# A post-norm decoder layer on one core: the second norm's rows on GpSimd, four reciprocals and one group's token norm in other places of VectorE's queue

## The chip, the cores and the metric

The kernel runs on one core of a Trainium2 chip. A core has five engines with queues of their own: TensorE (matrix products and transposes, into the eight banks of PSUM), VectorE, ScalarE, GpSimd and SyncE (here it only issues DMAs). Each engine takes its instructions in the order in which they are written, and the engines wait for each other through semaphores only. An instruction that waits holds everything behind it on its engine.

The metric is the time of one execution on the device in microseconds, as the median of several executions. For the kernel before it is 237.04 us.

## What is computed

A decoder layer on 8 sequences of 128 tokens with 128 channels, in float32:

```python
x = _layernorm(x + _L0_attn_ref(x, gamma, beta, Wq, Wk, Wv, Wo), axis=-1)
x = _layernorm(x + _L0_xattn_ref(ctx_2048, x, b, itok), axis=-1)
x = _layernorm(x + _L0_ffn_ref(x, router_w, gate_w, up_w, down_w), axis=-1)

def _layernorm(x, axis=-1, eps=1e-05):
    m = jnp.mean(x, axis=axis, keepdims=True)
    v = jnp.var(x, axis=axis, keepdims=True)
    return (x - m) / jnp.sqrt(v + eps)
```

The self-attention first norms its input (with gamma and beta), then has 16 heads of 64 channels with a softmax over the 128 tokens of a sequence. The cross attention has 16 heads of 8 channels over 128 context rows, with a bias per key and a mask from `itok`. The feed-forward part has 8 experts of 256 hidden units, of which a router picks two per token; all eight are computed and weighted.

## The kernel before

**Tiling.** Tokens lie on the 128 partitions. `b` (0 to 7) is a block of 128 tokens; two of them are a group (`grp`, 0 to 3). In self-attention a *unit* `n` (0 to 31) is four heads of work on 128x512 scores; two units are a *stage*. One loop, `for n in range(STEPS)`, is written out for each engine, and step `n` holds unit `n` and what other parts are due by tables and small functions: `X2_STEP(b)`, `PXS_STEP(b)`, `MX_STEP(b)` and others for the cross attention, and from step 33 on one expert per step. Nothing but these tables and the order of the code in a step sets the order on an engine.

**A unit.** TensorE writes scores for two units of a stage (L1094). VectorE takes the negated maxima of one unit, `NMX` (L854). ScalarE takes the exponentials `EX` and their sums `SUM` (L658). VectorE takes the reciprocals `RCP` of the sums (L961), GpSimd multiplies `EX` by them (L523), TensorE transposes the result (L1050), and VectorE copies it out as `PTs` (L915). The scores of stage `k` wait for the exponentials of unit `2k-2`, because they reuse its bank. In this kernel the reciprocal of unit `n` stands late in step `n`, behind the copies of that step, and waits there for ScalarE's exponentials of the same unit.

**Tokens.** `token_norm(grp)` (L746) writes the two normalised blocks of a group, `XHAT`, in step `NORM_STEP[grp]`. It needs `RS`, a power that GpSimd takes (L456). TensorE transposes `XHAT` (`xt`), VectorE scales it into `XTF` (L754), ScalarE rounds it to `XTh` and VectorE takes the rest, `XTl` (L760). The projections of the group read both (L1075 to L1079).

**The second norm.** The result of the cross attention of block `b` is added to `X1` and becomes `Y2` (L922 or L986). VectorE takes its mean and variance (`TMV`, `TVE`). One to two steps later, in step `X2_STEP(b) - 1`, GpSimd takes the power `TRS` (L505), and at the end of VectorE's step the row `X2 = (Y2 - mean) * TRS` follows (L980). These steps are 28, 30, 36, 38, 44, 46, 52 and 54. TensorE transposes `X2` in the next step. `Y2`, `TMV`, `TVE` and `TRS` have two buffers each, by `b % 2`.

Other names that the prediction uses: `X1` (L863) is the first norm's row; L832 takes the maxima of the cross attention's scores; `MR` (L848) is what is left of these maxima after rounding; `WVl` (L470) is the low part of the weights of the values, made on GpSimd.

Of the kernel before, what the change touches and what calls it, by code (L numbers as in the profile page):

```python
# [10 lines left out]
ALU = mybir.AluOpType  # L11
# [5 lines left out]
B = 8  # L17
# [5 lines left out]
NU = B * UB  # L23
# [38 lines left out]
X2_STEP = lambda b: PXS_STEP(b) + 3  # L62
# [27 lines left out]
    return [k - 1, k] if n % 4 == 2 and 0 <= k < NS else []  # L90


NORM_STEP = (None, 1, 7, 10)
SETUP = {3: [("xt", 1)], 8: [("xt", 2)], 14: [("xt", 3)]}


# [57 lines left out]
def decoder_layer(nc, x_in, ctx_keys, ctx_values, seq_len, gamma, beta, wq, wk, wv, wo, key_bias, router_w, gate_w, up_w,  # L154
                  down_w, out):
    stack = ExitStack()
    with stack:
# [7 lines left out]
        def at(name, kb, shape, dt=F32):  # L165
            n = SIZE[dt]
            for size in shape[1:]:
                n *= size
            assert kb * KB + n <= ARENA, name
            return nc.alloc_sbuf_tensor_at(name, shape, dt, offset=base + int(kb * KB))  # L170

        def shelf(kb, end):
# [14 lines left out]
        X2 = at("X2", 0, [P, B, D])  # L187
# [60 lines left out]
        Y2 = put("Y2", [P, 2, D])  # L248
# [4 lines left out]
        HALF = put("HALF", [P, B])  # L253
        NMX = put("NMX", [P, 4, HU])
        SUM = put("SUM", [P, 4, HU])
        RCP = put("RCP", [P, 4, HU])
# [9 lines left out]
        TMV = put("TMV", [P, 2, 2])  # L266
        TVE = put("TVE", [P, 2])
        TRS = put("TRS", [P, 2])
# [37 lines left out]
            exp_done sum_recip p_norm v_full v_done pt_full pt_done pv_full o_done pj_full y_added var_y rstd_y x_normed  # L306
            kt_done qt_full qh_done q_read qt_done rows_ready rows_out fixed_rows
            sx_full maxx_done mt_full mxh_done mxr_done mt_done st_full e32_done px_full
            px_read ot_full num_done var_ready rstd_ready x2_normed x2t_full x2h_done x2l_done rw_split
            router_full router_read route_exp weights_ready vparts_ready wh_done wl_done wd_in  # L310
            g_full u_full tanh_done gated hu_done dn_full y_read y_acc last_var last_rstd out_ready stored""".split()
        s = {n: sem(n) for n in names}
# [126 lines left out]
        def _(pool):  # L439
            g = nc.gpsimd  # L440
# [47 lines left out]
            for n in range(STEPS):  # L488
# [12 lines left out]
                for b in range(B):  # L501
                    if X2_STEP(b) - 1 == n:

                        pool.wait_ge(s["var_ready"], b + 1)
                        g.tensor_tensor(TRS[:, b % 2:b % 2 + 1], TVE[:, b % 2:b % 2 + 1], HALF[:, 0:1],  # L505
                                        ALU.pow).then_inc(s["rstd_ready"], 1)
                for b in range(B):
                    if MX_STEP(b) == n:

# [206 lines left out]
        def _(dve):  # L716
            v = nc.vector
            chain = [0]

            def mark(ins):  # L720

                chain[0] += 1
                ins.then_inc(s["dve_link"], 1)

            def link(ins):

                mark(ins)
                dve.wait_ge(s["dve_link"], chain[0])

            def token_stats(i, bs):  # L730

                dve.wait_ge(x_in_sem[min(i, 1)], 16)
                for b in bs:
                    ins = v.bn_stats(BST[:, b, :], X[:, b, :])
                link(ins)
                for b in bs:
                    ins = v.bn_aggr(BMV[:, b, :], BST[:, b, :])
                link(ins)
                c = slice(bs[0], bs[-1] + 1)
                v.tensor_scalar(VE[:, c], BMV[:, c, 1], EPS, None, ALU.add).then_inc(s["stats_x"], 1)  # L740

            def token_norm(grp):

                dve.wait_ge(s["rstd_x"], min(grp, 2) + 1)
                for b in range(GB * grp, GB * grp + GB):
                    v.tensor_scalar(XHAT[:, b, :], X[:, b, :], BMV[:, b, 0:1], RS[:, b:b + 1], ALU.subtract,  # L746
                                    ALU.mult).then_inc(s["xhat_done"], 1)
# [67 lines left out]
            def first_norm_stats(grp):  # L815
# [7 lines left out]
                link(ins)  # L823
                v.tensor_scalar(YVE[:, :], YMV[:, :, 1], EPS, None, ALU.add).then_inc(s["var_y"], 1)

            def scores_max(x):

                b, u = divmod(x, UB)
                if u == 0 and b >= 2:
                    dve.wait_ge(s["mt_full"], b - 1)  # L830
                dve.wait_ge(s["sx_full"], x + 1)
                v.tensor_reduce(NMX2[:, b % 2, HU * u:HU * u + HU],  # L832
                                shared("sx", x)[:, :].rearrange("q (h k) -> q h k", h=HU),
                                axis=AX_X, op=ALU.max, negate=True).then_inc(s["maxx_done"], 1)
# [16 lines left out]
            for n in range(STEPS):  # L851
                if n < NU:
                    dve.wait_ge(s["s_full"], n // 2 + 1)
                    v.tensor_reduce(NMX[:, n % 4, :], bank[S_BANK[n % 3]][:, :].rearrange("q (h k) -> q h k", h=HU),  # L854
                                    axis=AX_X, op=ALU.max, negate=True).then_inc(s["max_done"], 1)
                if n == 0:
                    token_stats(1, range(GB, 2 * GB))
                for grp in range(NG):
# [8 lines left out]
                for x in xs[:1]:  # L867
                    scores_max(x)
# [49 lines left out]
                for b in range(B):  # L918
                    if PXS_STEP(b) + 1 == n and n < F0:

                        dve.wait_ge(s["num_done"], b + 1)
                        link(v.tensor_tensor(Y2[:, b % 2, :].rearrange("q (h d) -> q h d", h=H),  # L922
                                             NUM[:, :].rearrange("q (h d) -> q h d", h=H),
                                             X1[:, b, :].rearrange("q (d h) -> q h d", h=H), ALU.add))
                        link(v.bn_stats(TST[:, :], Y2[:, b % 2, :]))
                        link(v.bn_aggr(TMV[:, b % 2, :], TST[:, :]))
                        v.tensor_scalar(TVE[:, b % 2:b % 2 + 1], TMV[:, b % 2, 1:2], EPS, None, ALU.add).then_inc(s["var_ready"], 1)
# [3 lines left out]
                for x in xs[1:]:  # L931
                    scores_max(x)
# [23 lines left out]
                for grp in range(1, NG):  # L956
                    if NORM_STEP[grp] == n:
                        token_norm(grp)
                if n < NU:
                    dve.wait_ge(s["exp_done"], n + 1)  # L960
                    v.reciprocal(RCP[:, n % 4, :], SUM[:, n % 4, :]).then_inc(s["sum_recip"], 1)  # L961
                if n == 4:
                    token_stats(2, range(2 * GB, B))
                for p in range(2 * NG):
# [9 lines left out]
                        if p == 2 * NG - 1:  # L974
                            first_norm_stats(grp)
                for b in range(B):
                    if X2_STEP(b) - 1 == n:

                        dve.wait_ge(s["rstd_ready"], b + 1)
                        v.tensor_scalar(X2[:, b, :], Y2[:, b % 2, :], TMV[:, b % 2, 0:1], TRS[:, b % 2:b % 2 + 1],  # L980
                                        ALU.subtract, ALU.mult).then_inc(s["x2_normed"], 1)
                for b in range(B):
                    if PXS_STEP(b) + 1 == n and n >= F0:

                        dve.wait_ge(s["num_done"], b + 1)
                        link(v.tensor_tensor(Y2[:, b % 2, :].rearrange("q (h d) -> q h d", h=H),  # L986
                                             NUM[:, :].rearrange("q (h d) -> q h d", h=H),
                                             X1[:, b, :].rearrange("q (d h) -> q h d", h=H), ALU.add))
                        link(v.bn_stats(TST[:, :], Y2[:, b % 2, :]))
                        link(v.bn_aggr(TMV[:, b % 2, :], TST[:, :]))  # L990
                        v.tensor_scalar(TVE[:, b % 2:b % 2 + 1], TMV[:, b % 2, 1:2], EPS, None, ALU.add).then_inc(s["var_ready"], 1)
# [341 lines left out]
```

## Time and profile before

| | us |
|---|---|
| plain runs, median of 3 (lowest, highest) | 237.04 (236.82, 237.06) |
| the profiled execution | 236.23 |
| its span, first to last instruction | 234.4 |
| TensorE busy | 219.3 |
| VectorE busy | 180.8 |
| ScalarE busy | 135.0 |
| GpSimd busy | 109.0 |

All views below are of the profiled execution, with times from the start of its span. A name like "L854" is a line of the kernel before. In the views, PE is TensorE, DVE is VectorE, ACT is ScalarE, POOL is GpSimd. Buffer numbers and digits at the end of names are left out there, so `X2` and `X1` both read `X`, and `Y2` reads `Y`. An engine's next row can start up to a tenth of a microsecond before the last one ends, since the end of a row is the time at which its result has been written.

### The profile page before, as it was taken

The numbers are of one execution on the slowest core, as the hardware profiler recorded it, in microseconds if no ns is written. First come the engines' busy times: TensorE is split into PE (matmuls) and PEld (weight loads), VectorE is DVE, ScalarE is ACT, GpSimd is POOL, SyncE is SP. The second block draws the span as 40 slices with busy tenths as digits, with TensorE's granted clock in tenths as the row PEclk, the third lists the DMA queues.
The fourth block names the chain that finished last, engine by engine and source line by source line (L and its number), as shares of the span: only waits on it lengthen the run. The fifth ranks groups of instructions, "written<-read, shape, count | busy, mean of one in ns | idle before, by whom it ended". The sixth has DMA issues, their size and how long they took to land.

```text
span 234.4 us, 6468 instructions
## 1 busy us (share of the span) xinstructions
PE 219.3 (94%) x2360; PEld 204.5 (87%) x2360; DVE 180.8 (77%) x474; ACT 135.0 (58%) x465; POOL 109.0 (46%) x159
## 2 busy tenths in 40 slices
PE   8798899999999899999798999999999999999991
PEld 7688789989999799889578899999999999999991
DVE  2488788888777995569994989967899478859865
ACT  3478667577674757975447434477445664544540
POOL 2476688676954486424463013732134323422431
PEclk9999999999999999999999999999999999999997
DMA  5996030438640016030033040430000000000010
GB/s 147 338 416 268 3 102 3 116 72 250 185 133 3 0 41 167 7 91 17 0 106 103 4 108 0 113 99 3 0 3 26 5 3 0 24 3 0 0 28 22
DMA packets 18040, 17.61 MB, mean 75 GB/s; under 512 B 3310, under 2 KB 16120, under 8 KB 17336
## 3 DMA queue, kind: packets, MB, share of 16 engines
q1 hardware_dynamic: 17144, 16.66, 23.6%
q10 hardware_dynamic: 864, 0.53, 0.9%
q8 instruction: 19, 0.31, 0.6%
q14 instruction: 13, 0.11, 0.2%
HBM read 11.69 MB, written 5.25 MB: 72 GB/s over the span
## 4 chain that ended last, share of the span: by engine, by line
PE 63%; DVE 21%; issue 5%; ACT 5%; DMA 2%; POOL 2%; SPq 1%; POOLq 0%; DVEq 0%; ACTq 0%
PE bank L1289 9%; PE bank L1044 7%; PE bank L1045 6%; PE bank L1046 6%; PE bank L1050 6%; PE bank L1120 6%; PE bank L1094 5%; PE bank L1133 5%; DVE NMX L854 4%; DVE NMX L832 3%; ACT EX L658 3%; PE bank L1263 3%; PE bank L1075 2%; PE bank L1189 2%; PE bank L1079 2%
## 5 line engine op out<-in xcount | busy, mean ns | idle before, releaser
L658 ACT ACTIVATE EX<-bank,NMX 128x128 f32<-128x128 f32 x128 | 45.9, 373 | 35.4 <-DVE NMX L854 35.3
L523 POOL TENSOR_TENSOR EX<-EX,RCP 128x512 f32<-128x512 f32 x32 | 33.3, 1043 | 25.3 <-DVE RCP L961 24.9
L636 ACT ACTIVATE SG<-bank 128x512 f32<-128x512 f32 x32 | 19.1, 597 | 36.0 <-PE bank L1046 36.0
L1289 PE MATMUL bank<-WD,HT 128*128 128x128 f32 x256 | 34.5, 278 | 0.3 <-DVE HT L908 0.3
L888 DVE SCALAR_TENSOR_TENSOR SG<-SG,bank 128x512 f32<-128x512 f32 x32 | 21.9, 683 | 14.8 <-ACT SG L636 14.7
L1289 PEld LDWEIGHTS bank<-WD,HT 128*128 128x128 f32 x256 | 31.2, 192 | 0.9 <-issue 0.9
L534 POOL TENSOR_TENSOR Z<-WY,Z 128x256 f32<-128x256 f32 x26 | 19.0, 730 | 26.5 <-ACT WY L651 26.5
L915 DVE COPY PTs<-bank 128x512 f32<-128x512 f32 x32 | 22.0, 687 | 8.8 <-PE bank L1050 8.6
L658 ACT ACTIVATION_READ_ACCUMULATOR EX<-bank,NMX 128x1 f32 x128 | 27.0, 211 | 0.0
L832 DVE TENSOR_REDUCE NMX<-bank 128x4 f32<-128x512 f32 x32 | 21.8, 681 | 2.2 <-PE bank L1177 2.2
L854 DVE TENSOR_REDUCE NMX<-bank 128x4 f32<-128x512 f32 x32 | 21.3, 666 | 1.3 <-PE bank L1094 1.3
L903 DVE TENSOR_TENSOR HT<-bank,SG 128x512 f32<-128x512 f32 x31 | 21.3, 688 | 1.1
L1094 PE MATMUL bank<-Ks,Qs 64*128 64x128 f32 x256 | 18.6, 284 | 2.6 <-ACT EX L658 1.6
L1044 PE MATMUL bank<-X2Th,WGh 128*128 128x256 f32 x64 | 20.6, 323 | 0.0
L1050 PE MATMUL bank<-ID,EX 128*128 128x128 f32 x128 | 20.0, 279 | 0.2 <-POOL EX L523 0.2
L1094 PEld LDWEIGHTS bank<-Ks,Qs 64*128 64x128 f32 x256 | 15.7, 187 | 4.9 <-issue 2.6
L1044 PE MATMUL bank<-X2Th,WUh 128*128 128x256 f32 x64 | 19.6, 306 | 0.2 <-DVE SG L888 0.2
L651 ACT ACTIVATE WY<-bank,WT 128x128 f32<-128x128 f32 x60 | 18.5, 362 | 0.7 <-DVE WT L813 0.7
L1045 PE MATMUL bank<-X2Tl,WUh 128*128 128x256 f32 x64 | 18.1, 282 | 0.0
L1046 PE MATMUL bank<-X2Th,WUl 128*128 128x256 f32 x64 | 18.0, 282 | 0.0
L1046 PE MATMUL bank<-X2Th,WGl 128*128 128x256 f32 x64 | 18.0, 281 | 0.0
L1045 PE MATMUL bank<-X2Tl,WGh 128*128 128x256 f32 x64 | 18.0, 281 | 0.0
(167 smaller groups left out, 591.4 us busy)
## 6 DMA issues: line engine op xcount, KB each, us to landing
k_rows<-KT SPq DMA_DIRECT2D x12, 192.0 KB, 3.5
KP<-k_rows SPq DMA_DIRECT2D x4, 576.0 KB
q_rows<-QT SPq DMA_DIRECT2D x12, 192.0 KB, 2.5
QP<-q_rows SPq DMA_DIRECT2D x8, 288.0 KB
RAWG<-in_L_ffn_gate_w SPq DMA_DIRECT2D x1, 1024.0 KB, 9.5
RAWU<-in_L_ffn_up_w SPq DMA_DIRECT2D x1, 1024.0 KB, 11.4
WD<-in_L_ffn_down_w SPq DMA_DIRECT2D x1, 1024.0 KB, 10.6
WV<-in_L_attn_Wv SPq DMA_DIRECT2D x1, 512.0 KB, 6.9
```

The lines of the kernel that those rows point to most:

```text
L523: g.tensor_tensor(e, e, RCP[:, n % 4, :, None].broadcast_to([P, HU, P]), ALU.mult).then_inc(s["p_norm"], 1)
L658: ins = a.activation(EX[:, n % 3, j * P:(j + 1) * P], bank[S_BANK[n % 3]][:, j * P:(j + 1) * P], ACT.Exp, bias=NMX[:, n % 4, j:j + 1], acc ...
L832: v.tensor_reduce(NMX2[:, b % 2, HU * u:HU * u + HU], shared("sx", x)[:, :].rearrange("q (h k) -> q h k", h=HU), axis=AX_X, op=ALU.max, ne ...
L854: v.tensor_reduce(NMX[:, n % 4, :], bank[S_BANK[n % 3]][:, :].rearrange("q (h k) -> q h k", h=HU), axis=AX_X, op=ALU.max, negate=True).the ...
L888: v.scalar_tensor_tensor(gated, gated, 1.0, g_bank(f)[:, :], ALU.add, ALU.mult).then_inc(s["gated"], 1)
L915: v.tensor_copy(PTs[:, k % 4, :], shared("pt", k)[:, :]).then_inc(s["pt_done"], 1)
L1044: mm(out_ap, ah, bh, start=True, stop=False)
L1045: mm(out_ap, ah, bl, start=False, stop=False)
L1046: return mm(out_ap, al, bh, start=False, stop=True)
L1050: ins = turn(to[:, j * P:(j + 1) * P], src(j), ID[:, :])
L1094: ins = mm(bank[S_BANK[(2 * k + j) % 3]][:, at_], Qs[r, k % 2, c, q], Ks[r, k % 2, c, q], start=True, stop=True)
L1289: ins = mm(to[:, h2 * D:(h2 + 1) * D], HT[:, f % 2, i, h2 * P:(h2 + 1) * P], WD[:, e, i, :], start=i == 0, stop=i == 1)
```

## The change

Three things are done.

1. The row `X2` of the second norm moves from VectorE (end of the step) to GpSimd, right behind the power `TRS` of the same block, in the same step. Behind the power GpSimd waits for its own semaphore. The semaphore `rstd_ready` goes. Since `Y2` is now read by GpSimd, VectorE waits for `x2_normed` of block `b - 2` before it writes `Y2` of block `b`.
2. The reciprocals of units 0 to 3 move from the end of their own step to behind the maximum of the next step. From unit 4 on they stand where they stood; step 4 has two of them, those of units 3 and 4.
3. `token_norm(1)`, the second group's `XHAT`, moves from the end of step 1 to the end of step 0.

```diff
-NORM_STEP = (None, 1, 7, 10)
+NORM_STEP = (None, 0, 7, 10)
+EARLY = 4
...
                         pool.wait_ge(s["var_ready"], b + 1)
-                        g.tensor_tensor(TRS[:, b % 2:b % 2 + 1], TVE[:, b % 2:b % 2 + 1], HALF[:, 0:1],
-                                        ALU.pow).then_inc(s["rstd_ready"], 1)
+                        link(g.tensor_tensor(TRS[:, b % 2:b % 2 + 1], TVE[:, b % 2:b % 2 + 1], HALF[:, 0:1], ALU.pow))
+                        g.tensor_scalar(X2[:, b, :], Y2[:, b % 2, :], TMV[:, b % 2, 0:1], TRS[:, b % 2:b % 2 + 1],
+                                        ALU.subtract, ALU.mult).then_inc(s["x2_normed"], 1)
...
+            def sums_recip(n):
+                dve.wait_ge(s["exp_done"], n + 1)
+                v.reciprocal(RCP[:, n % 4, :], SUM[:, n % 4, :]).then_inc(s["sum_recip"], 1)
+
...
+                if 0 < n <= EARLY:
+                    sums_recip(n - 1)
                 if n == 0:
                     token_stats(1, range(GB, 2 * GB))
...
                         dve.wait_ge(s["num_done"], b + 1)
+                        if b >= 2:
+                            dve.wait_ge(s["x2_normed"], b - 1)
...
-                if n < NU:
-                    dve.wait_ge(s["exp_done"], n + 1)
-                    v.reciprocal(RCP[:, n % 4, :], SUM[:, n % 4, :]).then_inc(s["sum_recip"], 1)
+                if EARLY <= n < NU:
+                    sums_recip(n)
...
-                for b in range(B):
-                    if X2_STEP(b) - 1 == n:
-
-                        dve.wait_ge(s["rstd_ready"], b + 1)
-                        v.tensor_scalar(X2[:, b, :], Y2[:, b % 2, :], TMV[:, b % 2, 0:1], TRS[:, b % 2:b % 2 + 1],
-                                        ALU.subtract, ALU.mult).then_inc(s["x2_normed"], 1)
```

The added wait on `x2_normed` stands at both places that write `Y2`.

The order on VectorE from the copy of `Ks` in step 0 to the copy of `PTs` in step 2, before and after (in these rows each name has the number of its tensor behind it, and a bank its own):

```order
L771 COPY Ks_78<-bank7 128x512
L961 RECIPROCAL RCP_118<-SUM_117 128x4
L854 TENSOR_REDUCE NMX_116<-bank3 128x4
L746 TENSOR_SCALAR XHAT_58<-X_49,BMV_120,RS_122 128x128 x2
L961 RECIPROCAL RCP_118<-SUM_117 128x4
L854 TENSOR_REDUCE NMX_116<-bank6 128x4
L771 COPY Ks_78<-bank1 128x512
```

```order
L773 COPY Ks_78<-bank7 128x512
L748 TENSOR_SCALAR XHAT_58<-X_49,BMV_120,RS_122 128x128 x2
L860 TENSOR_REDUCE NMX_116<-bank3 128x4
L830 RECIPROCAL RCP_118<-SUM_117 128x4
L860 TENSOR_REDUCE NMX_116<-bank6 128x4
L830 RECIPROCAL RCP_118<-SUM_117 128x4
L773 COPY Ks_78<-bank1 128x512
```

The pair `XHAT` has gone ahead of the maximum of unit 1, and each reciprocal from in front of a maximum to behind it.

VectorE again, from the second `PTs` in step 3 to `XTl` in step 4, before and after:

```order
L915 COPY PTs_105<-bank1 128x512
L953 CAST RWh_133<-RW_132 128x8
L955 TENSOR_TENSOR RWl_134<-RW_132,RWh_133 128x8
L961 RECIPROCAL RCP_118<-SUM_117 128x4
L854 TENSOR_REDUCE NMX_116<-bank3 128x4
L771 COPY Ks_78<-bank4 128x512
L760 TENSOR_TENSOR XTl_54<-XTF_59,XTh_53 128x256
```

```order
L923 COPY PTs_105<-bank1 128x512
L963 CAST RWh_133<-RW_132 128x8
L965 TENSOR_TENSOR RWl_134<-RW_132,RWh_133 128x8
L860 TENSOR_REDUCE NMX_116<-bank3 128x4
L830 RECIPROCAL RCP_118<-SUM_117 128x4
L773 COPY Ks_78<-bank4 128x512
L762 TENSOR_TENSOR XTl_54<-XTF_59,XTh_53 128x256
```

The reciprocal of unit 3 now stands behind the maximum of unit 4; the rest is as it was.

GpSimd in steps 28 and 29, before and after:

```order
L500 TENSOR_TENSOR YRS_126<-YVE_125,HALF_115 128x2
L505 TENSOR_TENSOR TRS_130<-TVE_129,HALF_115 128x1
L523 TENSOR_TENSOR EX_106<-EX_106,RCP_118 128x512
L511 CAST MXT_65<-MR_66 16x128
L512 TENSOR_TENSOR MXT_65<-MR_66,MXT_65 16x128
```

```order
L501 TENSOR_TENSOR YRS_126<-YVE_125,HALF_115 128x2
L506 TENSOR_TENSOR TRS_130<-TVE_129,HALF_115 128x1
L507 TENSOR_SCALAR X2_50<-Y2_110,TMV_128,TRS_130 128x128
L525 TENSOR_TENSOR EX_106<-EX_106,RCP_118 128x512
L513 CAST MXT_65<-MR_66 16x128
L514 TENSOR_TENSOR MXT_65<-MR_66,MXT_65 16x128
```

`X2` now stands between the power and the multiplication of `EX`; on VectorE it stood between the reciprocal of unit 28 and the maximum of unit 29, and has gone from there.

## Rows read from the trace of the kernel before

**Rows 1.** The page's first part: busy time, share and instructions of each engine.

```profile
PE 219.3 (94%) x2360; PEld 204.5 (87%) x2360; DVE 180.8 (77%) x474; ACT 135.0 (58%) x465; POOL 109.0 (46%) x159
```

**Rows 2.** Waits of TensorE from 124 us on: total us, times, longest.

```profile
PE bank L1044 <- DVE MR L848: 0.7, 1, 0.7
...
PE bank L1263 <- DMA QP<-MXT: 0.3, 1, 0.3
```

**Rows 3.** Timeline, TensorE: start, duration, row, then idle time before and its releaser.

```profile
19.94 1.16 PE L1094 MATMUL bank<-Ks,Qs 64*128 64x128 f32 x16 [0.72 <-ACT EX L658]
...
24.46 0.39 PE L1079 MATMUL bank<-XTl,WQh 128*128 128x256 f32 x1 [0.66 <-DVE XTl L760]
```

**Rows 4.** Timeline, VectorE, steps 1 to 4.

```profile
14.77 0.66 DVE L854 TENSOR_REDUCE NMX<-bank 128x4 f32<-128x512 f32 x1
15.35 2.25 DVE L746 TENSOR_SCALAR XHAT<-X,BMV,RS 128x128 f32<-128x128 f32 x2
...
22.53 0.17 DVE L955 TENSOR_TENSOR RWl<-RW,RWh 128x8 fp32r<-128x8 f32 x1
...
23.99 0.42 DVE L760 TENSOR_TENSOR XTl<-XTF,XTh 128x256 fp32r<-128x256 f32 x1
```

**Rows 5.** Timeline, GpSimd, the same steps.

```profile
13.57 0.70 POOL L456 TENSOR_TENSOR RS<-VE,HALF 128x2 f32<-128x2 f32 x1 [0.69 <-DVE VE L740]
15.24 1.28 POOL L470 TENSOR_TENSOR WVl<-WV,WVh 128x512 fp32r<-128x512 f32 x1 [0.96 <-ACT WVh L595]
16.47 1.04 POOL L523 TENSOR_TENSOR EX<-EX,RCP 128x512 f32<-128x512 f32 x1
...
22.98 1.04 POOL L523 TENSOR_TENSOR EX<-EX,RCP 128x512 f32<-128x512 f32 x1 [0.61 <-DVE RCP L961]
```

**Rows 6.** Timeline, ScalarE: the end of unit 1 and the start of unit 2.

```profile
17.23 0.23 ACT L658 ACTIVATION_READ_ACCUMULATOR EX<-bank,NMX 128x1 f32 x1
18.29 0.37 ACT L658 ACTIVATE EX<-bank,NMX 128x128 f32<-128x128 f32 x1 [0.83 <-DVE NMX L854]
```

**Rows 7.** All `XHAT` rows: smallest, median and largest ns, first and last start.

```profile
L746 DVE TENSOR_SCALAR XHAT<-X,BMV,RS x8: 336/345/1253, 5.7 to 44.7; 128x128 f32<-128x128 f32 x8
```

**Rows 8.** Timeline, GpSimd and VectorE: a later `XTl` and what ran beside it.

```profile
38.66 0.39 POOL L544 CAST KT<-CKT 128x256 bf16<-128x256 f32 x1
38.73 0.60 DVE L760 TENSOR_TENSOR XTl<-XTF,XTh 128x256 fp32r<-128x256 f32 x1
```

**Rows 9.** Groups of GpSimd by form: busy us, mean ns, idle us before.

```profile
L512 POOL TENSOR_TENSOR MXT<-MR,MXT 16x128 bf16<-16x128 f32 x8 | 3.3, 419 | 0.6
...
L478 POOL TENSOR_SCALAR MPT<-KIX,SLF 8x128 bf16<-8x128 f32 x3 | 2.1, 708 | 0.3
```

**Rows 10.** Timeline, VectorE, steps 28 and 29.

```profile
112.18 0.17 DVE L961 RECIPROCAL RCP<-SUM 128x4 f32<-128x4 f32 x1
112.39 1.16 DVE L980 TENSOR_SCALAR X<-Y,TMV,TRS 128x128 f32<-128x128 f32 x1
...
114.58 0.68 DVE L832 TENSOR_REDUCE NMX<-bank 128x4 f32<-128x512 f32 x1
```

**Rows 11.** Timeline, GpSimd, the same steps.

```profile
111.81 0.55 POOL L505 TENSOR_TENSOR TRS<-TVE,HALF 128x1 f32<-128x1 f32 x1
112.43 1.04 POOL L523 TENSOR_TENSOR EX<-EX,RCP 128x512 f32<-128x512 f32 x1
```

**Rows 12.** Timeline, TensorE: the scores that the maximum at 114.58 reads.

```profile
113.62 0.39 PE L1177 MATMUL bank<-KP,QP 78*128 78x128 bf16 x4
```

**Rows 13.** The chain that ended last, steps 30 and 31: start, duration, engine.

```profile
121.81 0.23 DVE X L980
...
124.34 0.29 DVE MR L848
```

**Rows 14.** Timeline, TensorE and VectorE, step 36: scores and their maximum.

```profile
145.56 0.40 PE L1177 MATMUL bank<-KP,QP 78*128 78x128 bf16 x4
...
146.00 0.69 DVE L832 TENSOR_REDUCE NMX<-bank 128x4 f32<-128x512 f32 x1
```

## What I expect of the change

> **What bounds the kernel now.** I read the first part of the page, then TensorE's waits, then the chain that ended last, and then the timelines of the engines in the two stretches where that chain leaves TensorE. TensorE is busy for 94% of the span and VectorE for 77% [rows 1]. "Busy" is modelled, so the waits are the better guide. Behind 124 us TensorE waits for only 0.7 us (for `MR` of VectorE) and 0.3 us (for a DMA of maxima) in its two longest waits [rows 2]. An edit to VectorE in the last 110 us can therefore win only a few tenths there. What can be won lies ahead of it: in the first 25 us, where TensorE stands for 0.72 us until ScalarE's exponentials are done and for 0.66 us until `XTl` is there [rows 3], and in steps 28 to 31, where the chain runs almost without a break through VectorE up to `MR` [rows 13].
>
> **First part: reciprocals and the second group's rows.** Before, VectorE normalises the second group's tokens (`XHAT`) in step 1. The two instructions start at 15.35 and take 2.25 us together [rows 4]. GpSimd is meanwhile busy with `WVl` (15.24 to 16.52) and with `EX` (16.47 to 17.51) [rows 5], and the second `XHAT` ends 0.09 us behind `EX`. So both instructions were held by GpSimd. The chain has them on it. ScalarE ends the exponentials of unit 1 at 17.46 and starts those of unit 2 at 18.29, after 0.83 us of waiting for the maximum [rows 6].
>
> After, `XHAT` stands in step 0. It waits for `RS`, which GpSimd ends at 14.27 [rows 5]. GpSimd's next instruction starts at 15.24, so nothing holds `XHAT`. At the size of an undisturbed pair (0.34 us each by the median of its eight rows [rows 7]; two overlap, and I put 0.52 us, an estimate, until the next can start) the maximum of unit 1 starts at about 14.81, against 14.77 before [rows 4]. ScalarE's unit 1 moves by 0.04 us and ends at 17.50. The maximum of unit 2 is ready long before, because no reciprocal and no `XHAT` stand ahead of it. Unit 2 starts at 17.52 instead of 18.29, which is 0.77 us earlier, and the scores for which TensorE stood move from 19.94 to 19.18. TensorE has waited 0.72 us there [rows 3], so it can take nearly all of it.
>
> This isn't yet the gain, because TensorE waits once more, for `XTl` at 24.46 [rows 3]. I go through VectorE's queue. `RWl` moves from 22.53 [rows 4] to 21.77. Now the maximum of unit 4 follows at once (21.86), and the reciprocal of unit 3 stands behind it. That maximum takes 0.58 us until the next can start, so the reciprocal runs at 22.44 and ends at 22.62. The copy of `Ks` follows (0.60 us) and `XTl` is issued at about 23.13, against 23.99 before. But GpSimd's `EX` of unit 3 starts only when that reciprocal is there. It was at 22.98 before [rows 5] and is at 22.70 now, so it runs to 23.74. Before, `XTl` was issued 0.03 us ahead of the end of `EX` and took 0.42 us. Now it is issued into the middle of it. What happens to `XTl` beside GpSimd is shown by a later one: issued at 38.73, it takes 0.60 instead of 0.42 us, and ends 0.28 us behind GpSimd's CAST (38.66 to 39.05) [rows 8]. With the same 0.28 us, `XTl` ends at 24.02 instead of 24.41. The gain is 0.39 us, and I take **0.40**. Undisturbed it would end at 23.55, a gain of 0.86.
>
> The Trainium skill (SBUF — State Buffer, Who interferes with whom) says that a VectorE instruction with two inputs in SBUF contends with a GpSimd instruction that reads SBUF, and that the one that comes second waits until the first is through. By that rule this term is near 0.40 and not 0.86; the trace agrees with it in the 0.60 us of [rows 8]. I had the term from that row alone.
>
> Behind 24.46 the chain stays on TensorE for many steps, and no load from memory is on the chain there, so the shift is carried on. The other three reciprocals move behind a maximum of about 0.6 us each. Their `EX` on GpSimd is then up to 0.35 us earlier or as before (unit 1: it starts when the exponentials end, as before), and the transposes that read it come two steps later. I cost them at nothing; the cover is those two steps, and without it each would cost up to 0.6 us.
>
> **Second part: the second norm on GpSimd.** Eight VectorE instructions go (`X2`, of the form of `XHAT`, 0.34 us alone [rows 7]), and eight on GpSimd come, each behind a power of 0.55 us. The new one isn't in the trace. From below, a two-input instruction of 128 columns takes 0.42 us; from above, GpSimd's own TENSOR_SCALAR of 128 columns takes 0.71 us [rows 9]. It is the same operation form, so I take 0.71. The VectorE wait for the power goes as well, and the waits on `x2_normed` that are added ahead of `Y2` are for a norm two tokens' blocks back, done several steps before.
>
> Where does it fall on the path?
>
> - Step 28 (`b` 0). The VectorE row took 1.16 us, beside an `EX` on GpSimd (112.43 to 113.47) [rows 10, 11]. After, the maximum of unit 29 follows the reciprocal at 112.27, and the first-norm pair `X1` (L863) is issued at 112.87. GpSimd ends the power at 112.36 [rows 11], runs `X2` from 112.44 to 113.15 and `EX` from 113.11 to 114.15. The first `X1` is ready behind `X2`, the second is held until `EX` ends and ends at 114.23. The cross maximum L832 then starts at 114.15, where it started at 114.58 [rows 10]: **0.43**. With nothing held it could gain 1.1, but the scores that it reads are ready on TensorE only at 114.01 [rows 12], which caps it at 0.55.
> - Step 30 (`b` 1). The chain has 0.23 us of it, and it leads over the last exponentials to `MR` at 124.34 [rows 13], for which TensorE waits 0.7 us [rows 2]: **0.23**. GpSimd's `X2` ends ahead of the reciprocal that the next `EX` waits for.
> - Steps 36 and 44 (`b` 2 and 4). What follows on VectorE in step 36 is a maximum of scores that TensorE ends at 145.96, and it started at 146.00 [rows 14]. So at most 0.04 us can come of it, step 44 shows the same order, and I count **0** for both. What is late next is those scores themselves.
> - `b` 3, 5, 6, 7: the chain is on TensorE. **0**.
>
> **The sum.** 0.40 + 0.43 + 0.23 = 1.06 us. The profiled execution took 236.23 (span 234.4), so its like would take 235.2. The median of the plain runs is 237.04, 0.8 above the profiled one, and from it I get **236.0 us**, 0.45% faster. About 0.2% (0.5 us) is what a measurement of this kernel can tell from no change.
>
> **The rivals.**
>
> - Nothing is held by GpSimd: `XTl` runs free (0.86) and `X1` gains up to the cap (0.55), with 0.23 for step 30. Sum 1.64, **235.4 us**. For it: the `XHAT` pair let go as soon as GpSimd ended, and the new phase of `EX` may differ by some tenths from my walk. Against it: the 0.60 us row.
> - The moved norm gives its gain back. In step 28 the `X1` pair waits out `X2` and `EX`, and L832 starts at 113.44 plus the duration of `X2`. At 1.14 us nothing is left there. Step 30 then keeps its 0.23 and the first part 0.40: **236.4 us**. If step 30 is also absorbed, 0.40 is left: 236.6. The Trainium skill (Perfetto Trace Analysis, Optimizing Scalar/DVE Operations) speaks for this one: it warns that work handed from VectorE to GpSimd may not help, since the two share a port. The trace shows such a hold in the 1.16 us of [rows 10], but without the moved row.
> - The first part doesn't come through, because one of the loads or a bank that the chain doesn't name is next at 20 to 25 us; with the second part alone 0.66 or less is left, down to nothing: **236.4 to 237.0 us**.
> - Slower. GpSimd's `X2` with its two column operands is far dearer than any row shows. The place is step 28 again: each us beyond 1.14 is a us on the path. The whole change turns at 1.14 + 0.63 = 1.77 us, and is measurably slower from about 2.2 us; at 2.5 us it gives **237.8 us**. Against it: 0.71 is the dearest row of 128 columns.
>
> **How the numbers follow.** Forecast 0.45; nothing held 0.2; given back 0.15; first part lost 0.13; slower 0.07. The first two are faster by over 0.2% nearly always, the third often and the fourth sometimes: faster 0.77, same 0.15, slower 0.08. The range must reach the free case with the spread of a median (0.2 us below 235.4) and down to a gain of one or two tenths: 235.1 to 236.9.
>
> **What would show it.** Right: the `XHAT` pair of step 0 in about 0.6 us; ScalarE without the 0.83 us ahead of unit 2; TensorE's scores at about 19.2; `XTl` lengthened to some 0.9 us with its end near 24.0; on GpSimd eight rows of about 0.7 us; one `X1` of step 29 lengthened; `MR` of step 31 earlier by about a microsecond in all. Wrong: `XHAT` again over 1 us, `X2` over 1.1 us on GpSimd, or a TensorE wait of the size of the gain that is new behind 25 us.

## The result, and the profile after

| | before | after |
|---|---|---|
| plain runs of one session, median (lowest, highest) | 236.68 (236.22, 237.36), 17 runs | 235.12 (234.69, 236.96), 17 runs |
| the profiled execution | 236.23 | 235.48 |
| its span | 234.4 | 233.7 |

The ratio is 0.994, with a 95% interval of 0.9926 to 0.9954: 1.6 us less by the medians, 1.1 to 1.75 us by the interval. Forecast was 236.0 us from a median of 237.04, that is 1.06 us less, with a range of 235.1 to 236.9; the measured 235.12 lies at its lower edge.

The first part of the page after, which answers to [rows 1]. GpSimd has 6.4 us more, VectorE 3.0 us less:

```profile
PE 219.2 (94%) x2360; PEld 204.4 (87%) x2360; DVE 177.8 (76%) x466; ACT 135.0 (58%) x465; POOL 115.4 (49%) x167
```

TensorE's waits after: total, times, longest. The first two rows are of 25 to 124 us, the last of 124 us on, which answers to [rows 2]:

```profile
PE bank L1084 <- DVE XTl L762: 1.4, 1, 1.4
PE bank L1055 <- DVE NMX L838: 1.2, 1, 1.2
...
PE bank L1268 <- DMA QP<-MXT: 0.5, 2, 0.3
```

Two things stand out. The wait for `XTl` in front of which the change put its first part has grown from 0.66 us [rows 3] to 1.4 us. And of the two waits of TensorE for the cross maximum, 1.2 to 1.3 us each, only one is left. The one that went stood in step 29 before:

```profile
115.32 0.44 PE L1050 MATMUL bank<-ID,X 128*128 128x128 f32 x2 [1.30 <-DVE NMX L832]
```

**One table for all kernels.** The gains of single profiled executions don't compare well, since each has its own start and its own luck with DMAs. So I cut each span at four points: the start of the first maximum (`NMX` of unit 0, 11.92 in the kernel before), TensorE's first product with `XTl` of the second group (24.46, [rows 3]), `MR` of step 31 (124.34, [rows 13]), and TensorE's second product of `QP` and `KP` behind it (128.91), which needs the DMA of these maxima. The last column runs from there to the last output row (232.11). "WKl" is the start of the last `WKl` row on GpSimd, which tells how late the weights had come.

| kernel | plain median | WKl | to XTl | to MR | to QP,KP | to end |
|---|---|---|---|---|---|---|
| before | 236.68 to 236.99 | 11.59 | 12.54 | 99.88 | 4.57 | 103.20 |
| after (whole change) | 235.12 | 12.82 | 12.87 | 98.26 | 4.94 | 103.16 |
| e1 rows X2 only | 235.34 | 12.41 | 12.53 | 98.41 | 5.40 | 103.06 |
| e2 early part only | 236.71 | 11.78 | 12.51 | 99.76 | 4.86 | 103.06 |
| e3 XHAT only | 237.11 | 11.79 | 12.67 | 99.87 | 4.90 | 103.27 |
| e4 reciprocals only | 236.67 | 12.96 | 12.94 | 99.78 | 4.97 | 103.17 |
| e5 EARLY = 3 | 234.78 | 13.02 | 13.72 | 98.45 | 4.81 | 103.03 |
| e6 split in step 6 | 234.72 | 11.77 | 11.84 | 98.51 | 5.12 | 102.99 |
| e7 both | 234.73 | 11.60 | 11.69 | 98.64 | 5.07 | 103.28 |
| e8 first X2 only | 235.43 | 11.86 | 12.53 | 98.67 | 4.71 | 103.09 |
| e9 X2 twice | 235.41 | 12.89 | 12.97 | 98.27 | 4.92 | 103.62 |
| e10 two inputs | 235.96 | 12.51 | 12.74 | 99.05 | 5.03 | 103.34 |
| e11 second X2 only | 236.81 | 12.88 | 12.54 | 99.66 | 5.28 | 103.38 |
| e12 e1, split in step 6 | 235.46 | 11.94 | 12.55 | 98.64 | 4.74 | 103.16 |

The kernel before had a median of 236.99 beside e1 to e4 (29 runs), 236.82 beside e5 to e8 (12 runs) and 236.90 beside e9 to e12 (27 runs).

The second column of stretches ("to MR") holds the whole gain: 1.62 us. The profiled executions differ by only 0.75 us because after's lost 0.33 us up to `XTl`, 0.37 us at the DMA and 0.21 us ahead of the first maximum.

**Step 28 after.** VectorE, then GpSimd; they answer to [rows 10] and [rows 11]:

```profile
111.98 0.68 DVE L838 TENSOR_REDUCE NMX<-bank 128x4 f32<-128x512 f32 x1
112.58 0.17 DVE L830 RECIPROCAL RCP<-SUM 128x4 f32<-128x4 f32 x1
112.66 0.66 DVE L860 TENSOR_REDUCE NMX<-bank 128x4 f32<-128x512 f32 x1
113.24 0.66 DVE L871 TENSOR_SCALAR X<-Y,YMV,YRS 128x128 f32<-128x128 f32 x2
113.75 0.69 DVE L838 TENSOR_REDUCE NMX<-bank 128x4 f32<-128x512 f32 x1
```

```profile
112.21 0.55 POOL L506 TENSOR_TENSOR TRS<-TVE,HALF 128x1 f32<-128x1 f32 x1
112.87 0.90 POOL L507 TENSOR_SCALAR X<-Y,TMV,TRS 128x128 f32<-128x128 f32 x1
113.75 1.03 POOL L525 TENSOR_TENSOR EX<-EX,RCP 128x512 f32<-128x512 f32 x1
```

From the end of the reciprocal (112.75, before 112.35) the cross maximum starts at 113.75, before at 114.58: 1.00 us behind it instead of 2.23, a gain of 1.23 us. The pair `X1` (L871) starts in the middle of GpSimd's `X2`, yet takes only 0.66 us. In the kernel before the same pair had no row of GpSimd beside it:

```profile
114.07 0.64 DVE L863 TENSOR_SCALAR X<-Y,YMV,YRS 128x128 f32<-128x128 f32 x2
```

In both kernels the next row starts 0.51 us behind the start of the pair. `X2` in turn takes 0.90 us there, and 0.79 to 0.80 us in its other seven places. `EX` comes only when the pair is nearly through. All eight `X2` rows on GpSimd:

```profile
L507 POOL TENSOR_SCALAR X<-Y,TMV,TRS 128x128 f32<-128x128 f32 x8 | 6.5, 810 | 0.8
```

**Steps 3 and 4**, in e2 (the early part alone, whose weights came as early as in the kernel before): VectorE, GpSimd, TensorE. They answer to [rows 3] and to the last rows of [rows 4] and [rows 5]:

```profile
14.38 0.60 DVE L747 TENSOR_SCALAR XHAT<-X,BMV,RS 128x128 f32<-128x128 f32 x2
...
21.60 0.56 DVE L960 CAST RWh<-RW 128x8 fp32r<-128x8 f32 x1
22.19 0.17 DVE L962 TENSOR_TENSOR RWl<-RW,RWh 128x8 fp32r<-128x8 f32 x1
...
23.54 0.91 DVE L761 TENSOR_TENSOR XTl<-XTF,XTh 128x256 fp32r<-128x256 f32 x1
```

```profile
20.83 1.30 POOL L471 TENSOR_TENSOR WVl<-WV,WVh 128x512 fp32r<-128x512 f32 x1
23.12 1.04 POOL L524 TENSOR_TENSOR EX<-EX,RCP 128x512 f32<-128x512 f32 x1 [0.99 <-DVE RCP L829]
```

```profile
19.21 1.16 PE L1100 MATMUL bank<-Ks,Qs 64*128 64x128 f32 x16
...
24.50 0.39 PE L1085 MATMUL bank<-XTl,WQh 128*128 128x256 f32 x1 [1.43 <-DVE XTl L761]
```

The pair `XHAT` takes 0.60 us in step 0, and the scores start at 19.21 without a wait, as forecast. Then both gains are lost to two holds in a row: the cast `RWh`, a row of 8 columns, takes 0.56 us and ends 0.03 us behind GpSimd's `WVl`; `XTl` takes 0.91 us beside `EX`.

### The profile page after: what moved, and what is told of

It reads as the page before. It is cut to its first block, busy times and chain, and to the rows that moved or that the text cites. A ratio compares the mean times of both kernels' runs of the same rounds, so it can differ in the third digit from the quotient of the medians.

```text
span 233.7 us, 6474 instructions
## 1 busy us (share of the span) xinstructions
PE 219.2 (94%) x2360; PEld 204.4 (87%) x2360; DVE 177.8 (76%) x466; ACT 135.0 (58%) x465; POOL 115.4 (49%) x167
## 3 DMA queue, kind: packets, MB, share of 16 engines
HBM read 11.69 MB, written 5.25 MB: 72 GB/s over the span
## 4 chain that ended last, share of the span: by engine, by line
PE 66%; DVE 17%; ACT 5%; issue 4%; DMA 4%; POOL 2%; SPq 2%; POOLq 0%; DVEq 0%; ACTq 0%
PE bank L1294 10%; PE bank L1049 7%; PE bank L1050 6%; PE bank L1051 6%; PE bank L1055 6%; PE bank L1125 6%; PE bank L1138 5%; PE bank L1099 5%; DVE NMX L860 3%; ACT EX L660 3%; PE bank L1194 3%; PE bank L1268 2%; DVE NMX L838 2%; DMA QP<-MXT 2%; PE bank L1080 2%
```

## The experiments

**e1 to e4: the parts alone.** e1 is the kernel after with the early part undone:

```diff
-NORM_STEP = (None, 0, 7, 10)
-EARLY = 4
+NORM_STEP = (None, 1, 7, 10)
+EARLY = 0
```

> Only the second norm's row goes to GpSimd; reciprocals and XHAT stay as before. Theory 'second part': the X1 pair of step 29 isn't held by GpSimd's X2 (0.66 us for the pair, as in the trace of after), so step 28 gives about 1.2 us and step 30 another 0.23, of which the DMA of the maxima at 128 us takes some 0.3 back: 1.0 to 1.3 us faster than before. Rival 'split as forecast': 0.43 + 0.23 = 0.66 us faster.

Measured: 235.34 us, ratio 0.9937 (0.9924 to 0.9949). The rows `X2` alone give as much as the whole change, as far as the plain runs can tell.

e2 keeps the early part and leaves `X2` and its semaphores as in the kernel before.

> Only the first part: XHAT of the second group in step 0 and four reciprocals behind the next maximum; X2 stays on VectorE. Theory 'second part': XTl is held by EX in most executions and a late weight load can take the rest, so 0 to 0.4 us faster. Rival 'split as forecast': 0.40 us faster. Rival 'free': 0.86 us faster.

Measured: 236.71 us, ratio 0.9995 (0.998 to 1.001). The first part, for which I had 0.40 us, is worth nothing that can be told. TensorE reaches `XTl` 0.03 us earlier than before (12.51, 12.54), and the stretch behind it is 0.12 us shorter (99.76, 99.88).

e3 is e2 with the reciprocals in their own steps, e4 is e2 with the second group's norm in step 1:

```diff
-EARLY = 4
+EARLY = 0
```

```diff
-NORM_STEP = (None, 0, 7, 10)
+NORM_STEP = (None, 1, 7, 10)
```

> XHAT of the second group at the end of step 0, but each reciprocal in its own step; X2 on VectorE. In front of the maximum of unit 1 now stand XHAT and the reciprocal of unit 0. If the held pair alone was what cost in step 1, this gives as much as both early edits together or more (EX of unit 3 starts as early as its reciprocal, ahead of the maximum, so XTl is less held): 0.4 to 0.8 us faster. If the reciprocals are what matters: nothing, within 0.2 us of before.

> The four reciprocals behind the next maximum, XHAT still in step 1 and X2 on VectorE. The maximum of unit 2 still stands behind the held XHAT pair, so at most the 0.09 us of a reciprocal is won, and EX of units 0 to 3 is later by up to 0.6 us: within 0.2 us of before, or up to 0.5 us slower where XTl is held. If reciprocals are what matters: as fast as both early edits together.

Measured: e3 237.11 us, ratio 1.0009 (0.9998 to 1.002); e4 236.67 us, ratio 0.9987 (0.9977 to 0.9998). Neither half does the work alone. In e3 the pair is quick in step 0 (14.51, 0.60 us), but the maximum of unit 2 still stands behind the reciprocal of unit 1, which waits for ScalarE:

```profile
17.84 0.18 DVE L829 RECIPROCAL RCP<-SUM 128x4 f32<-128x4 f32 x1 [2.06 <-ACT EX L659]
```

In e4 `XTl` takes 0.91 us, in e3 0.42 us. So the hold on `XTl` comes with the reciprocals, as forecast. This hold is also why e4's profiled execution is 0.40 us late at `XTl`: the row takes 0.49 us more and starts 0.09 us earlier behind the first maximum. That e4 is 0.13% faster by its plain runs all the same stays open; that execution (237.03) was among the slower of e4's twelve.

**e5 to e7: the two holds.** The kernel after with the reciprocal of unit 3 back in front of the maximum (e5), with the split of the router's weights in step 6 (e6), and with both (e7):

```diff
-EARLY = 4
+EARLY = 3
```

```diff
-                if n == 3:
+                if n == 6:
                     dve.wait_ge(s["rw_in"], 16)
```

> The whole change, with one difference: the reciprocal of unit 3 stands back in front of the maximum of unit 4 (EARLY = 3). Theory A (XTl is lengthened from 0.42 to 0.91 us because the reciprocal of unit 3 and with it GpSimd's multiplication of EX were put where XTl runs): GpSimd's EX of unit 3 runs about 0.6 us earlier against VectorE's queue, XTl takes 0.42 us again, TensorE's wait for it falls from 1.43 us to about 1.1 us, and the kernel gains 0.3 us on the whole change (about 234.8 beside 235.1). Rival B (the hold was only seen, something else ends TensorE's wait): XTl short, wait and time unchanged. Rival C (XTl is lengthened by its place beside other GpSimd work, whatever the reciprocal): XTl still 0.9 us.

> The whole change, with the split of the router's weights (RWh, RWl) moved from step 3 to step 6. In step 3 RWh waits out GpSimd's WVl and takes 0.55 us instead of 0.16, and the maximum of unit 4 stands behind it. Theory A (this hold, which my forecast overlooked, is what took the first part's 0.40 us): VectorE reaches the maximum of unit 4 some 0.6 us earlier (0.55 of the held cast and 0.1 of the subtraction), XTl is issued 0.6 us earlier but still beside EX, TensorE resumes 0.4 to 0.6 us earlier, and the kernel gains 0.4 us on the whole change (about 234.7). Rival B (WVl holds the next two-input instruction or TensorE waits for another thing): no gain, 235.1.

> Both edits at once: the reciprocal of unit 3 in front of the maximum of unit 4, and the split of the router's weights in step 6. Theory A (two holds in a row made the first part worth nothing): XTl at 0.42 us and issued 0.5 us earlier, TensorE resumes about 1.0 us earlier than in the whole change, and the kernel takes about 234.2. Rival B (behind 25 us other waits take most of it back): TensorE resumes 1.0 us earlier but the time is 234.8 to 235.1.

Measured: e5 234.78 us, ratio 0.9924 (0.9904 to 0.9945); e6 234.72 us, 0.9931 (0.9906 to 0.9955); e7 234.73 us, 0.9913 (0.9897 to 0.9928). VectorE and TensorE of e6, then of e7:

```profile
22.34 0.66 DVE L773 COPY Ks<-bank 128x512 f32<-128x512 f32 x1
22.91 0.91 DVE L762 TENSOR_TENSOR XTl<-XTF,XTh 128x256 fp32r<-128x256 f32 x1
...
23.88 0.39 PE L1084 MATMUL bank<-XTl,WQh 128*128 128x256 f32 x1 [0.76 <-DVE XTl L762]
```

```profile
23.15 0.41 DVE L762 TENSOR_TENSOR XTl<-XTF,XTh 128x256 fp32r<-128x256 f32 x1
...
23.62 0.39 PE L1084 MATMUL bank<-XTl,WQh 128*128 128x256 f32 x1 [0.61 <-DVE XTl L762]
```

In the table "to XTl" is 12.54 before, 11.84 in e6 and 11.69 in e7: 0.70 and 0.85 us gained, where the change with both holds gained 0.03 (e2). So theory A holds for `XTl`: with both holds gone the path is as short as forecast for the free case (0.86). In time, rival B of e7 is nearer, as I had expected 234.2; e12 below shows what takes a part of it back. By the medians e7 is 0.4 us faster than the change, and its ratio's interval (from four runs) ends at 0.9928, where that of the change begins at 0.9926. e5, e6 and e7 can't be told from each other. e5's profiled execution had late weights, and nothing but the 0.41 us of its `XTl` can be read from its first 25 us.

**e12: what the moved split gives without the early part.** e1 with the split in step 6 (the same diff as e6).

> The kernel before, with the eight rows X2 on GpSimd and the split of the router's weights in step 6, and nothing else of the change (reciprocals and the second group's rows stand where they stood). It separates what the early part gains once its two holds are gone from what the moved split gains by itself. Theory A (the early part is worth 0.4 us once RWh and XTl aren't held, the split 0.3 us by itself, since RWh and RWl take VectorE 0.38 us ahead of XTl): the time is about 235.05, between 235.34 of the rows X2 alone and 234.73 of all edits; TensorE resumes 0.3 to 0.4 us earlier than without it. Rival B (all of the 0.6 us is the moved split): about 234.75. Rival C (VectorE's queue isn't what TensorE waits for there): 235.34.

Measured: 235.46 us, ratio 0.9944 (0.993 to 0.9958), the same as e1. "To XTl" is 12.55. The reciprocal of unit 3 then waits for ScalarE in place of `RWl`:

```profile
23.07 0.18 DVE L830 RECIPROCAL RCP<-SUM 128x4 f32<-128x4 f32 x1 [0.30 <-ACT EX L660]
```

So the split alone gains nothing at `XTl`, and the 0.7 us between e12 and e7 (235.46, 234.73) are the early part's, once its holds are gone. Theory A had the sum right and the shares wrong: 0.3 for the split was 0, 0.4 for the early part 0.7.

At its new place the split has a price, which the column "to MR" holds. In step 6 it stands ahead of the next maximum, and ScalarE waits longer for that. The scores that TensorE starts next are at 38.18 in e1 and 38.66 in e12, that is 13.62 and 13.84 us behind the first product with `XTl`. VectorE, ScalarE and TensorE of e12:

```profile
32.79 0.16 DVE L963 CAST RWh<-RW 128x8 fp32r<-128x8 f32 x1
...
33.86 0.37 ACT L660 ACTIVATE EX<-bank,NMX 128x128 f32<-128x128 f32 x1 [1.34 <-DVE NMX L860]
...
38.66 1.16 PE L1099 MATMUL bank<-Ks,Qs 64*128 64x128 f32 x16
```

In e1 ScalarE's wait is 1.06 us. The same distance is 13.49 us in after and 13.70 in e6, and 13.84 in e7. So about 0.2 us of the 0.85 that e7 gains at `XTl` are paid back in step 6, and the rest is about what the plain runs show beside e1 (235.34, 234.73).

**e8 and e11: which X2.** The kernel before with a single row `X2` on GpSimd, that of step 28 (`MOVED = 0`) or of step 30 (`MOVED = 1`):

```diff
+                        if b == MOVED:
+                            link(power)
+                            g.tensor_scalar(X2[:, b, :], Y2[:, b % 2, :], TMV[:, b % 2, 0:1], TRS[:, b % 2:b % 2 + 1],
+                                            ALU.subtract, ALU.mult).then_inc(s["x2_normed"], 1)
...
```

This is the part on GpSimd. On VectorE that one row goes, and the wait on `x2_normed` comes ahead of the one `Y2` that takes its buffer.

> The kernel before, with only the first of the eight rows X2 (that of step 28) on GpSimd. Theory A (nearly all of the second part's gain is made in step 28, as the trace puts 1.23 us there and 0.23 in step 30, and what the maxima's DMA takes back at 128 us doesn't depend on which of the two it came from): MR of step 31 about 1.2 us earlier, the kernel about 1.2 us faster than before. Rival B (the 0.7 us wait for MR is all that counts and DMA takes the rest): about 0.7 us faster, and then the further rows add what is missing to the 1.5 us of all eight. Rival C (the gain of all eight lies in the late steps, off the chain that I read): under 0.5 us.

> The kernel before, with only the second of the eight rows X2 (that of step 30) on GpSimd. By my prediction this place is worth 0.23 us, since the chain has 0.23 us of the row in step 30 and leads to MR. Theory A: MR of step 31 is 0.2 us earlier and the kernel 0.2 us faster, 236.6 where before is 236.8. Rival B (the wait for the maxima's DMA at 128 us takes it): MR earlier, time unchanged. Rival C (moving the late row also frees the step ahead of it): 0.5 us or more.

Measured: e8 235.43 us, ratio 0.9946 (0.9929 to 0.9962); e11 236.81 us, ratio 0.9996 (0.9986 to 1.0005). "To MR" is 99.88 before, 98.67 in e8 (1.21 less), 99.66 in e11 (0.22 less) and 98.41 with all eight (1.47 less). The two places add up, and nothing is left for the other six rows. By the medians, one instruction of the eight brings 1.4 of the 1.6 us. The 0.22 us of e11 are under what its plain runs can tell.

**e9: X2 twice.** Theory and rival of the prediction ("gives its gain back") part here: GpSimd is busy 0.85 us longer in each of the eight steps.

```diff
+                        link(g.tensor_scalar(X2[:, b, :], Y2[:, b % 2, :], TMV[:, b % 2, 0:1], TRS[:, b % 2:b % 2 + 1],
+                                        ALU.subtract, ALU.mult))
                         g.tensor_scalar(X2[:, b, :], Y2[:, b % 2, :], TMV[:, b % 2, 0:1], TRS[:, b % 2:b % 2 + 1],
                                         ALU.subtract, ALU.mult).then_inc(s["x2_normed"], 1)
```

> The whole change, with GpSimd's X2 done twice, one after the other (the first finished before the second starts), so that the norm costs GpSimd 0.85 us more in each of the eight steps. Theory A (GpSimd's X2 doesn't hold the pair X1, it is itself lengthened beside it, and GpSimd has slack behind it): in step 28 the pair X1 still takes 0.66 us and the maximum L838 starts where it did, EX of unit 28 starts 0.85 us later with nobody waiting for it, and the time stays at 235.1 to 235.4. Rival B, the one of my prediction that gives the gain back (X1 waits out X2 and EX, so each us on GpSimd beyond 1.14 is a us on the path): X1 lengthened, 235.8 or more. Rival C (the row X2 is late for TensorE's transpose in the next step): a new wait of TensorE for X2 in some step, 235.6 or more.

Measured: 235.41 us, ratio 0.9947 (0.9932 to 0.9963). VectorE and GpSimd in step 28, and TensorE in the last of the eight places:

```profile
113.34 0.66 DVE L873 TENSOR_SCALAR X<-Y,YMV,YRS 128x128 f32<-128x128 f32 x2
...
112.97 0.90 POOL L507 TENSOR_SCALAR X<-Y,TMV,TRS 128x128 f32<-128x128 f32 x1
113.97 0.79 POOL L509 TENSOR_SCALAR X<-Y,TMV,TRS 128x128 f32<-128x128 f32 x1
...
205.12 0.30 PE L1160 MATMUL bank<-ID,X 128*128 128x128 f32 x1 [0.36 <-POOL X L509]
```

The pair takes 0.66 us again, "to MR" stays at 98.27, and the `X2` that runs beside the pair takes 0.90 us, the one behind it 0.79. So the give-back rival is refuted in step 28. What the doubling costs is at the other end: TensorE waits 0.36 us for the last `X2`, and the stretch to the end is 103.62 instead of 103.16. So theory A holds in step 28, and the wait of rival C comes on top. It costs about 0.4 us in the profile and 0.3 by the medians, less than the 235.6 that I had put for it.

**e10: the quicker form on GpSimd.** The row leaves out the subtraction of the mean, so it does one operation where `X2` does two.

```diff
-                        g.tensor_scalar(X2[:, b, :], Y2[:, b % 2, :], TMV[:, b % 2, 0:1], TRS[:, b % 2:b % 2 + 1],
-                                        ALU.subtract, ALU.mult).then_inc(s["x2_normed"], 1)
+                        g.tensor_tensor(X2[:, b, :], Y2[:, b % 2, :], TRS[:, b % 2:b % 2 + 1].broadcast_to([P, D]),
+                                        ALU.mult).then_inc(s["x2_normed"], 1)
```

> The whole change, with GpSimd's X2 as an instruction with two tensor inputs (Y2 times TRS spread over the columns) and not as one with two column operands; the mean isn't subtracted. It asks which form holds VectorE's X1 pair in step 28. Theory A (X1 is held by GpSimd's two-input instructions such as EX, WVl and MXT, and not by the form of X2): the pair X1 in step 28 takes over 0.66 us, about 0.3 us or more beyond it if the second one waits for the end of GpSimd's row. Rival B (the pair ran free because of where it lay in time, in front of EX): X1 at 0.66 us again and the row on GpSimd lengthened.

Measured: 235.96 us, ratio 0.996 (0.9949 to 0.9971), 0.8 us slower than the change by the medians. VectorE and GpSimd in steps 28 and 29:

```profile
112.98 1.38 DVE L871 TENSOR_SCALAR X<-Y,YMV,YRS 128x128 f32<-128x128 f32 x2
114.24 0.68 DVE L838 TENSOR_REDUCE NMX<-bank 128x4 f32<-128x512 f32 x1
...
112.58 0.40 POOL L507 TENSOR_TENSOR X<-Y,TRS 128x128 f32<-128x128 f32 x1
112.94 1.04 POOL L525 TENSOR_TENSOR EX<-EX,RCP 128x512 f32<-128x512 f32 x1
```

GpSimd's row takes half the time (0.40 us), and the kernel loses. `EX` now starts 0.04 us ahead of the pair `X1` instead of 0.5 us behind its start, and holds it: 1.38 us instead of 0.66. The maximum starts at 114.24, 0.75 us later against the maximum ahead of it than in e1. Which instruction holds is told by this (`EX`, with two tensor inputs); whether a two-input `X2` would hold the pair as well isn't, since it was through when the pair began.

## Why the prediction was right, and where it was wrong

The forecast of 1.06 us less had the sign right, and the result lies just inside the range; measured are 1.6. The two parts are both mis-sized, in opposite directions: the first had 0.40 and gave 0 to 0.15, the second had 0.66 and gave 1.5. That the sum came as near as it did is in part luck, since the one error covers a part of the other. The rival "nothing is held by GpSimd" had the sum nearly exactly (1.64), but for other parts: it had 0.86 for `XTl`, which was held, and 0.55 for step 28, which gave 1.2.

- **XHAT in step 0, scores at 19.2**: as forecast (0.60 us; 19.21 in e2). That the reciprocals have to move with it is shown by e3.
- **XTl held, 0.40 left of it**: the hold is right (0.91 us beside `EX`, 0.42 in e3 and 0.41 in e7). The step that failed is the walk through VectorE's queue ahead of it, "`RWl` moves from 22.53 [rows 4] to 21.77. Now the maximum of unit 4 follows at once (21.86)". I moved the rows up with the durations that they had. But `RWh` moves up by 0.74 us (22.34 to 21.60) and GpSimd's `WVl` by only 0.26 (21.09 to 20.83). So `RWh`, which had started 0.03 us ahead of the end of `WVl` and taken 0.16 us, now starts 0.53 us ahead of it and takes 0.56. The maximum of unit 4 starts at 22.28 and `XTl` at 23.54, not at 21.86 and 23.13. e6 takes this row away and gets 0.70 us, e7 also the hold on `XTl` and gets 0.85.
- **The other three reciprocals, 0**: right. With these moved and that of unit 3 in its old place (e5, e7), the scores two stages on follow the first product with `XTl` by 7.35 and 7.36 us, before by 7.34. With that of unit 3 moved too, they follow by 7.20 us (e2); this is the 0.12 us in "to MR", and the forecast had no term for it.
- **What I didn't see at all**: the early part leans on the weights. `XHAT` in step 0 needs `RS`, which stands behind `WKl` on GpSimd; and `WKl` also holds the small `VE` on VectorE. With both in the place before, late weights cost nothing (e11: `WKl` at 12.88, "to XTl" 12.54). With the whole change they do: 12.51, 12.74, 12.87 and 12.97 us for `WKl` at 11.78, 12.51, 12.82 and 12.89 (e2, e10, after, e9). GpSimd and VectorE of after, where it can be seen:

```profile
12.82 1.28 POOL L462 TENSOR_TENSOR WKl<-WK,WKh 128x512 fp32r<-128x512 f32 x1
14.21 0.70 POOL L457 TENSOR_TENSOR RS<-VE,HALF 128x2 f32<-128x2 f32 x1
```

```profile
13.53 0.60 DVE L742 TENSOR_SCALAR VE<-BMV 128x2 f32<-128x2 f32 x1
14.04 0.68 DVE L773 COPY Ks<-bank 128x512 f32<-128x512 f32 x1
14.95 0.60 DVE L748 TENSOR_SCALAR XHAT<-X,BMV,RS 128x128 f32<-128x128 f32 x2 [0.23 <-POOL RS L457]
```

  These are single executions that agree with each other, and no run shifted the load on purpose. The tails of after (236.96) and e6 (236.58) would fit them, beside e1's five runs within 0.33 us; but the kernel before spreads by 1.1 us too, so what makes the spread stays open.
- **Step 28, 0.43**: it is 1.23 in after, 1.21 in e8. Two assumptions failed. "The first `X1` is ready behind `X2`, the second is held until `EX` ends": the pair isn't held by `X2` at all, and `EX` comes too late to hold it. And the cap, that the scores "are ready on TensorE only at 114.01": VectorE starts the maximum at 113.75, ahead of the product that I had taken for its input. In after the two products stand as follows, and the maximum reads the earlier one:

```profile
111.33 0.62 PE L1182 MATMUL bank<-KP,QP 78*128 78x128 bf16 x8
114.02 0.39 PE L1182 MATMUL bank<-KP,QP 78*128 78x128 bf16 x4
```

- **Step 30, 0.23**: right; 0.22 in e11, 0.26 between e8 and e1.
- **Steps 36, 44 and the other four, 0**: right. e8 has 98.67 and 103.09, e1 98.41 and 103.06.
- **X2 on GpSimd, 0.71**: it is 0.80 alone and 0.90 beside the pair. The bound from above was the nearer one, and below the real value.
- **The rival that gives the gain back**: refuted by e9, for step 28. The Trainium skill (Perfetto Trace Analysis, Optimizing Scalar/DVE Operations) warns that offloading between GpSimd and VectorE might not help, since they share an SBUF read port. Here the moved row helped by 1.5 us. What the warning is about shows in e10, where GpSimd's next row slides onto VectorE's pair and 0.8 us are lost.
- **Behind MR**: I had counted every tenth up to `MR` as won. TensorE's second product of `QP` and `KP` now waits for the DMA in most executions, though not in all (0.22 us in after, 0.70 in e1, none shown in e8 and e12). It does so in some where `MR` isn't earlier as well:

```profile
129.51 0.61 PE L1273 MATMUL bank<-QP,KP 81*128 81x128 bf16 x8 [0.57 <-DMA QP<-MXT]
```

  That is e11. In the kernel before TensorE has no break between the products that wait for `MR` and this one, so its 4.57 us are TensorE's own work. The other thirteen have 4.71 to 5.40 us, 0.14 to 0.83 us more, also where `MR` is no earlier (e2, e3, e4 and e11: 4.86 to 5.28). So the profiled execution of the kernel before was lucky at this place, which is a part of why it was fast against its plain runs. Whether an earlier `MR` lengthens it on the mean isn't settled by one profile each.

## What to carry to other kernels

When a row is moved up in a queue, every row behind it moves too, and each has to be held again against what the neighbour engine does at the new time. Here a cast of 8 columns, not named in the change, took the gain of a whole part. And when that cast was moved out of the way, it cost about 0.2 us at its new place. Where VectorE and GpSimd interfere, the order in which the long two-input rows fall matters more than the length of the row that is moved: a slow GpSimd row that keeps a long one away from VectorE's pair can be worth more than a quick one. Before a gain near the start of a kernel is booked, look whether the new place leans on a load whose landing varies.

## What the runs showed of the hardware

- GpSimd's TENSOR_SCALAR with two column operands (128x128, float32) and VectorE's TENSOR_SCALAR pair run side by side: the pair `X1` takes 0.66 us (0.64 without a neighbour), GpSimd's row 0.90 us (0.79 to 0.80 alone). Only GpSimd's row is clearly slowed, by a tenth of a microsecond, and neither waits for the other's end. The Trainium skill (SBUF — State Buffer, Who interferes with whom) says that where VectorE uses the pair of ports that it shares with GpSimd, whoever issues first has it for the whole instruction and the other fully blocks; here the pair `X1` came 0.37 us behind GpSimd's row and didn't block. Beside GpSimd's TENSOR_TENSOR `EX` the same pair did (1.38 us in e10, ending 0.38 us behind `EX`), and so did the cast `RWh` beside `WVl` (0.56 us for 0.16) and `XTl` beside `EX` (0.91 for 0.42). In these cases the trace agrees with the rule.
- On GpSimd one multiplication with two tensor inputs takes 0.40 us for 128x128, with a column spread over the row; the form with two column operands, which does two operations, takes 0.80 us. Whether the form or the second operation makes the difference isn't shown.
